# Four-stage graph network on one core: coefficients on GpSimd and ScalarE, last gathers taken by group, feed-forward interleaved with its transposes, normalisation scaling on ScalarE

**Profile.** One profiled execution on the slowest core, in us unless ns is written; L12 is line 12 of the kernel. 1 busy time (PEld: TensorE's weight loads), 2 busy tenths in 40 slices (PEclk: granted clock), 3 DMA queues, 4 the chain that ended last, 5 costly groups with the idle time before them and its releaser, 6 DMA issues.

```text
span 3012.7 us, 43859 instructions
## 1 busy us (share of the span) xinstructions
PE 1973.6 (66%) x15969; PEld 1452.5 (48%) x15969; DVE 2323.8 (77%) x4243; ACT 701.8 (23%) x1392; POOL 1235.6 (41%) x1034
## 2 busy tenths in 40 slices
PE   3664999998979663333333333333368499989992
PEld 2543555555546442332323322222346398889882
DVE  7888655214999848888888888888643999999994
ACT  2212344101037310111111111111113244434440
POOL 0002000230004017777777777777763000007993
PEclk8885999997989855555555555555568699999996
DMA  2001211141311014555555555455530000000001
GB/s 47 0 1 44 79 78 77 50 177 65 154 39 45 8 43 136 155 149 155 148 148 151 150 149 155 143 150 146 148 95 6 1 2 2 2 2 24 2 2 43
DMA packets 156714, 238.73 MB, mean 79 GB/s; under 512 B 68034, under 2 KB 85076, under 8 KB 154125
## 3 DMA queue, kind: packets, MB, share of 16 engines
q10 hardware_dynamic: 58176, 105.93, 10.9%
q0 software_dynamic: 32576, 59.60, 8.3%
q1 hardware_dynamic: 65805, 71.03, 7.0%
HBM read 152.80 MB, written 83.65 MB: 78 GB/s over the span
## 4 chain that ended last, share of the span: by engine, by line
PE 36%; POOL 29%; DVE 17%; issue 12%; DMA 4%; ACT 1%; POOLq 0%; SPq 0%; ACTq 0%; DVEq 0%
POOL shared L629 21%; POOL T L657 8%; PE bank L814 7%; PE bank L1076 5%; PE bank L1069 4%; PE bank L938 4%; PE bank L817 3%; DVE sort_memory L1527 3%; DVE sort_memory L1528 2%; PE bank L790 2%; DMA shared<-table,idx 2%; PE bank L713 2%; PE bank L715 1%; DMA idx<-m_dram 1%; PE bank L1052 1%
## 5 line engine op out<-in xcount | busy, mean ns | idle before, releaser
L629 POOL DMA_INDIRECT shared<-table,idx x808 | 814.0, 1007 | 407.9 <-issue 236.8
L897 PE MATMUL bank<-ident,shared 128*128 128x128 f32 x808 | 225.2, 434 | 666.6 <-DMA shared<-table,idx 666.6
L657 POOL DMA_INDIRECT T<-row_scan,last_row x50 | 259.8, 5196 | 727.8 <-DMA row_scan<-T 713.2
L897 PEld LDWEIGHTS bank<-ident,shared 128*128 128x128 f32 x808 | 144.5, 217 | 747.2 <-DMA shared<-table,idx 743.4
L1803 DVE TENSOR_TENSOR_SCAN shared<-shared,bank 128x512 f32<-128x512 f32 x202 | 258.5, 1280 | 171.1 <-PE bank L897 106.0
L1076 PE MATMUL bank<-shared,R 128*128 128x216 f32 (+1 forms) x1500 | 344.3, 360 | 0.0
L1256 ACT ACTIVATE shared<-bank 128x512 f32<-128x512 f32 x202 | 120.7, 597 | 944.8 <-PE bank L905 943.2
L2023 DVE TENSOR_TENSOR R<-R,doubled_memory 99x1368 bf16<-99x1368 bf16 x350 | 300.5, 859 | 0.0
L1069 PE MATMUL bank<-R 99*128 99x75 bf16 x6300 | 279.7, 200 | 24.8 <-issue 14.4
L1069 PEld LDWEIGHTS bank<-R 99*128 99x128 bf16 x6300 | 256.2, 99 | 73.8 <-issue 47.7
L1352 ACT ACTIVATE shared<-bank 128x450 f32<-128x450 f32 x350 | 195.9, 563 | 297.7 <-PE bank L1069 296.2
(11 more groups left out here) (370 smaller groups left out, 3132.8 us busy)
## 6 DMA issues: line engine op xcount, KB each, us to landing
shared<-restart_max ACTq DMA_DIRECT2D x202, 256.0 KB, 3.7
scan<-shared ACTq DMA_DIRECT2D x202, 256.0 KB, 3.3
shared<-count_dram SPq DMA_DIRECT2D x10, 2812.5 KB, 9.8
count_dram<-shared SPq DMA_DIRECT2D x7, 2812.5 KB, 8.5
shared<-table,idx POOLq DMA_INDIRECT x808, 3.4
idx<-m_dram SPq DMA_DIRECT2D x202, 2.0 KB
T<-keep_rows SPq DMA_DIRECT2D x2, 1575.0 KB, 6.9
row_scan<-T SPq DMA_DIRECT2D x12, 256.0 KB, 3.5
```

Source lines behind the costliest of these rows:

```text
L629: pool.indirect_dma_start(rows[:, s, j, :], None, table_dram, bass.IndirectOffsetOnAxis(ap=idx[s][:, j:j + 1], axis=0))\
L657: pool.indirect_dma_start(whole_rows[:, t, :], None, row_scan, bass.IndirectOffsetOnAxis(ap=last_row[:, t:t + 1], axis=0))\
L897: mm = pe.transpose(bank[s][:, j:512:4], rows[:, s, j, :], ident[:, :])
```

**Old kernel.**

| | us |
|---|---|
| median of 3 runs | 3013.02 |
| lowest, highest | 3009.45, 3013.31 |
| the profiled execution's own time | 3014.52 |
| its span in the trace | 3012.7 |
| busy: TensorE, VectorE, GpSimd, ScalarE | 1973.6, 2323.8, 1235.6, 701.8 |
| GpSimd's 25 last row gathers, first issue to the start of the last | 2733.13 to 2968.31 |

**Task.**

```python
def _layer(h, nbrs, Wr, Wi, br, bi, tr, ti, ebr, ebi):      # layer 0, twice; degree 66 for every node
    h = crelu(h @ W.T + b)
    w = _evolution_row(deg, tr, ti)                          # w[0], w[1], ... from a closed form of t
    out = w[0] * h
    for k in range(deg):
        out = out + w[1 + k] * h[nbrs[:, k]]
    return out + eb
...
def _L1_gnn_ref(...):                                        # graph convolution, relu, LayerNorm(gamma, beta), + x
...
def _L2_gnn_ref(...):
    h = x @ W_in_w + W_in_b
    max_diff = segment_max(h[src] - h[dst], dst)             # a gather of every edge's row
    h = concat([h, max_diff]) @ W_upd_w + W_upd_b
    h = h @ W_out_w + W_out_b
    x = layer_norm(x + h, ln1_g, ln1_b)
    f = gelu(x @ ffn1_w + ffn1_b) @ ffn2_w + ffn2_b
    return layer_norm(x + f, ln2_g, ln2_b)
...
def _L3_gnn_ref(...):                                        # out[col] * norm, summed by row, weighted edges
...
x = _layernorm(x + _L0_gnn_ref(...)); x = _layernorm(x + _L1_gnn_ref(...))
x = _layernorm(x + _L2_gnn_ref(...)); x = _layernorm(x + _L3_gnn_ref(...))
```

**Modification.**

1. **Start.** The scalars of layer 0's coefficients (about 45 small instructions) go from VectorE to GpSimd, and the 14 matrices made from them go from VectorE to ScalarE, after its first layer's evictions.
2. **End of the sort.** The neighbour codes are made ahead of the row tests and of the wait for `node_last`; the DMA of the chunks is issued before that of `node_last`.
3. **Norms.** In the two norms with a residual (`plus`), all 25 tiles are scaled on ScalarE, while VectorE applies gain, shift and residual by group; in the last norm ScalarE scales two tiles of each of the first six groups.
4. **Feed-forward.** Instead of all transposes of the normed rows and those of the first weights, then all groups' feed-forward, the order goes transposes 0, hidden 0, transposes 1, then hidden g+1, transposes g+2, second product g. The wait for stored scans and the root of the degrees move.
5. **Last aggregation.** The last 25 gathers have a semaphore for each group; the two operations over all 25 tiles become one instruction a tile, issued group by group behind the differences.

```diff
+            pool_steps = [0]
+            def pool_do(ins):
+                pool_steps[0] += 1
+                ins.then_inc(pool_step, 1)
+                pool.wait_ge(pool_step, pool_steps[0])
...
+            pool.wait_ge(loaded["t"], 64)
+            pool_do(pool.tensor_scalar(s_(ARG), tv[:, 0:2], root, None, ALU.mult))
...
+            pool_do(pool.tensor_scalar(s_(TMP + 2), s_(W1I), -1.0, None, ALU.mult))
+            pool.nop().then_inc(coefs_known, 1)
...
-            pe.wait_ge(coef_ready, 1)
+            pe.wait_ge(coef_ready, 14)
...
+            act.wait_ge(coefs_known, 1)
+            for l in range(2):
+                for c, w in enumerate((W1R, W1I, TMP + 2, W1R, W0R, W0I, TMP)):
+                    act.activation(coef[l][:, c, :], ident[:, :], ACT.Copy, scale=sc[:, w + l:w + l + 1]).then_inc(coef_ready, 1)
...
-            dve.wait_ge(loaded["t"], 64)
-            step(dve.tensor_scalar(s_(ARG), tv[:, 0:2], root, None, ALU.mult))
...
-            for l in range(2):
-                for c, w in enumerate((W1R, W1I, TMP + 2, W1R, W0R, W0I, TMP)):
-                    step(dve.tensor_scalar(coef[l][:, c, :], ident[:, :], sc[:, w + l:w + l + 1], None, ALU.mult))
-            dve.memset(above[:, :], 0).then_inc(coef_ready, 1)
+            step(dve.memset(above[:, :], 0))
...
# end of the sort, VectorE (the same instructions, in this order now)
             dve.tensor_tensor(keep_f[:, 1:SF], node_f[:, 1:SF], node_f[:, 0:SF - 1], ALU.is_equal).then_inc(dve_step, 1)
             dve.wait_ge(chunks_loaded, 16)
...
                 dve.tensor_scalar(v, v, float(r * T), None, ALU.add).then_inc(codes_ready, 1)
+            dve.wait_ge(v_ready, VJ["firsts", 0] + 1)
+            dve.tensor_tensor(row_tests, ..., nodes_of(P), ALU.is_le).then_inc(v_taken, 1)
...
+            dve.wait_ge(last_loaded, 16)
+            dve.tensor_tensor(keep_f[:, 0:1], node_f[:, 0:1], node_last[:, :], ALU.is_equal).then_inc(dve_step, 1)
...
+            dve.tensor_scalar(restart_f, keep_f, -NEG, NEG, ALU.mult, ALU.add).then_inc(list_ready, 1)
...
# ScalarE's part of the norms
+            def normalize_tiles(source, target, shared=False):
+                scaled_by[0] += 1
+                act.wait_ge(scales_ready, scaled_by[0])
+                for g in range(G - 1 if shared else G):
+                    for t in tiles(g)[2:4] if shared else tiles(g):
+                        normed_tile = act.activation(target[:, t, :], source[:, t, :], ACT.Identity, bias=st[:, 4, t:t + 1],
+                                                     scale=st[:, 1, t:t + 1])
+                    normed_tile.then_inc(tiles_normed, 1)
...
# layer_norm on VectorE
+                if plus is not None or shared:
+                    dve.scalar_tensor_tensor(st[:, 4, :], st[:, 0, :], -1.0, st[:, 1, :], ALU.mult, ALU.mult).then_inc(scales_ready, 1)
                 for g in range(G):
-                    for t in tiles(g):
+                    if plus is not None:
+                        by_act[0] += 1
+                        dve.wait_ge(tiles_normed, by_act[0])
+                    own = tiles(g) if not shared or g == G - 1 else tiles(g)[0:2]
+                    for t in own if plus is None else ():
                         last = dve.tensor_scalar(target[:, t, :], source[:, t, :], st[:, 0, t:t + 1], st[:, 1, t:t + 1],
                                                  ALU.subtract, ALU.mult)
...
+                    if shared and g < G - 1:
+                        by_act[0] += 1
+                        step(last)
+                        dve.wait_ge(tiles_normed, by_act[0])
+                        last = dve.memset(mark[:, :], 0.0)
...
# feed-forward, TensorE
-            turn_weights("w0", weights_stage[0], whole_weights_loaded, 16)
             pe.wait_ge(loaded["ffn"], 32)
+            turn_normed(0)
             hidden(0)
+            turn_normed(1)
             for g in range(G):
                 if g + 1 < G:
                     hidden(g + 1)
+                if g + 2 < G:
+                    turn_normed(g + 2)
+                if g == W0_AFTER:
+                    turn_weights("w0", weights_stage[0], whole_weights_loaded, 16)
                 pe.wait_ge(a_taken, AJ["ffn1", g, FFN // P - 1] + 1)
...
# last aggregation, VectorE
-            def add_whole_rows(n):
-                dve.wait_ge(whole_landed, 16 * T * (n + 1))
-                step(dve.tensor_tensor(whole_rows, whole_rows, per_node(row_of[:, 3, :]), ALU.mult))
-                step(dve.tensor_tensor(whole_rows, whole_rows, R2[:, :, :], ALU.add))
-                step(dve.memset(T4[:, N:NP], 0.0))
-            add_whole_rows(1)
+            step(dve.memset(T4[:, N:NP], 0.0))
             for a, b, groups in ((0, split_at, WG + split_at // WRC + 1), (split_at, N, 2 * WG)):
                 dve.wait_ge(wz_taken, groups)
                 dve.tensor_tensor(T4[:, a:b], T3[:, a + 1:b + 1], T3[:, a:b], ALU.subtract).then_inc(differences, 1)
             for g in range(G):
+                dve.wait_ge(node_rows_landed[g], 2 * 16 * len(tiles(g)))
+                for t in tiles(g):
+                    last = dve.scalar_tensor_tensor(whole_rows[:, t, :], whole_rows[:, t, :], row_of[:, 3, t:t + 1],
+                                                    R2[:, t, :], ALU.mult, ALU.add)
+                step(last)
                 take(("agg3", g), lambda b: dve.tensor_tensor(grows(R3, g), b, grows(whole_rows, g), ALU.add))
...
-            layer_norm(R3, X, x_next)
+            layer_norm(R3, X, x_next, shared=True)
```

More of the change, by code:

```diff
@@ L88 @@
 FREE_CHUNKS = 8
+W0_AFTER = 1
 BETWEEN = [[j for j in range(SORTED_FIRST, len(STAGES)) if (sum(WORK[:j]) - DONE) * (CHUNKS - FREE_CHUNKS) // (sum(WORK) - DONE) == c]
@@ L309, in gnn_kernel @@
         ajobs += [("mdT", 0)] + [job for g in range(G) for job in ([("mdT", g + 1)] if g + 1 < G else []) + [("uT", g)]]
-        ajobs += [("yT", g) for g in range(G)]
-        ajobs += [("w0", j) for j in range(-(-MT // 4))]
-        ajobs += [("ffn1", g, c) for g in range(G) for c in range(FFN // P)]
+        ajobs += [("yT", 0)] + [("ffn1", 0, c) for c in range(FFN // P)] + [("yT", 1)]
+        for g in range(G):
+            ajobs += [("ffn1", g + 1, c) for c in range(FFN // P)] if g + 1 < G else []
+            ajobs += [("yT", g + 2)] if g + 2 < G else []
+            ajobs += [("w0", j) for j in range(-(-MT // 4))] if g == W0_AFTER else []
         ajobs += [("w1", j) for j in range(-(-MT // 4))]
@@ L352, in gnn_kernel @@
         dve_step = sem("dve_step")
+        pool_step, coefs_known = sem("pool_step"), sem("coefs_known")
         keys_sorted, keys_turned, uppers_held = sem("keys_sorted"), sem("keys_turned"), sem("uppers_held")
@@ L415, in gnn_kernel @@
         table_stored = sem("table_stored")
-        ends_landed = [sem(f"ends_landed{g}") for g in range(G)]
+        node_rows_landed = [sem(f"node_rows_landed{g}") for g in range(G)]
         x_next = sem("x_next")
@@ L420, in gnn_kernel @@
         var_ready, std_ready = sem("var_ready"), sem("std_ready")
+        scales_ready, tiles_normed = sem("scales_ready"), sem("tiles_normed")
         out_stored = sem("out_stored")
@@ L458, in _ @@
             sp.dma_start(first_dram, firsts[:, :]).then_inc(firsts_stored, 16)
+            sp.wait_ge(neighbours_stored, 16)
+            sp.dma_start(chunk_nbr[0:MP, :].rearrange("p (t e) -> p t e", t=MT),
+                         m_dram[0:CHUNKS0 * CE].rearrange("(t p e) -> p t e", p=MP, e=CE)).then_inc(chunks_loaded, 16)
             sp.wait_ge(nodes_stored, 16)
@@ L461, in _ @@
                          allow_slow_non_contiguous=True).then_inc(last_loaded, 16)
-            sp.wait_ge(neighbours_stored, 16)
-            sp.dma_start(chunk_nbr[0:MP, :].rearrange("p (t e) -> p t e", t=MT),
-                         m_dram[0:CHUNKS0 * CE].rearrange("(t p e) -> p t e", p=MP, e=CE)).then_inc(chunks_loaded, 16)
             sp.wait_ge(list_ready, 3)
@@ L606, in _, with s_ @@
             pool.tensor_copy(iota_bf[:, :], iota_f[:, :]).then_inc(consts_ready, 1)
+            pool_steps = [0]
[3 more added lines that the diff above has]
+                pool.wait_ge(pool_step, pool_steps[0])
+            def s_(c, n=2):
+                return sc[:, c:c + n]
+            root = float(LEAVES) ** 0.5
+            pool.wait_ge(loaded["t"], 64)
+            pool_do(pool.tensor_scalar(s_(ARG), tv[:, 0:2], root, None, ALU.mult))
@@ new lines, in _ @@
+            pool_do(pool.tensor_scalar(s_(ARG + 2), s_(ARG), PI / 2, None, ALU.add))
+            pool_do(pool.tensor_scalar(s_(B_), tv[:, 2:4], root, None, ALU.mult))
+            pool_do(pool.tensor_scalar(s_(TMP, 4), s_(ARG, 4), 1.0 / (2 * PI), None, ALU.mult))
+            pool_do(pool.tensor_copy(sci[:, :], s_(TMP, 4)))
+            pool_do(pool.tensor_copy(s_(TMP, 4), sci[:, :]))
+            pool_do(pool.tensor_scalar(s_(MAG, 4), s_(TMP, 4), TWO_PI_HI, None, ALU.mult))
```

(100 more changed lines are left out.)

**Predicted.** The prediction took the stages to run one after another, with VectorE or TensorE alone carrying the chain where the change acts. Savings of 14 - 1 + 11 + 7.5 + 24 + 1.5 = 57 us gave 2956 us, range 2944 to 2970 us.

**Effect.** The kernel now needs 1.8% less time.

The changed kernel takes 2956.43 us (median of 4 runs, 2953.81 to 2958.68) against 3012.73 us for the kernel before, here over 4 runs: a ratio of 0.9816, 95% interval 0.9802 to 0.9829, 56.3 us less. Its profiled execution has a span of 2956.1 us against 3012.7 us.

What follows compares the result with a forecast made beforehand.

Steps and rivals of the forecast that it cites:

- End: Last aggregation: VectorE starts by group near 2951 us instead of idling for all 25 gathers; scaling starts 24 us earlier.
- Start: Ahead of the sort: VectorE waits for edges landing near 10 us, so the sort starts near 15 us, 14 us less.
- Feed-forward: TensorE's feed-forward: second group's product starts about 15 us earlier, some 7.5 us of transposes come back; 7.5 us less.
- Two norms: Norms with a residual: VectorE loses 1.11 us of scaling a group, less ScalarE's first group; 5.5 us each, 11 us.
- End of the sort: Codes come earlier, but ScalarE still waits for the list now finished after the row tests; plus 1 us.
- Sharing the last norm: Last norm: sharing it gives 1.5 us.
- The way to the other side: Counting stage: TensorE's granted clock share falls over a tenth; with late coefficients, about 3020 us; chance of slower 0.03.

**Why the prediction came out near, and which steps of it missed.**

The forecast was 2956 us with 2944 to 2970; measured were 2956.43 us. The main cause is as forecast: five savings in stages that run one after another, each on the engine that carried the chain there, so that they add. The largest is the end. VectorE now adds the last gathered rows group by group while GpSimd still gathers, instead of idling 32.79 us for all 25 gathers; by the traces 23.2 us. With the wait for all gathers put back alone the kernel took 2974.16 us, and the end of it took 21.3 us longer. That the total lies within 1 us of the forecast is luck: one term was 3.7 us too small and the five others together 4.0 us too favourable.

- **End, 24 us forecast, 23.2 us measured.** The forecast had the groups start at 2951 us in the times of the kernel before. They start at 2917.99 us, which is 2950.8 us in those times, as the last gathers resume 32.8 us earlier. The 4 us a group were right too (3.98). The traces add one wait for rows (0.93 us) that was not forecast.
- **Start, 14 us forecast, 13.2 us measured.** The edges were taken to land near 10 us; VectorE gets them at 11.25 us. With the coefficients put back on VectorE the kernel took 2969.1 us, 12.7 us more, so the sort passes on all that it gains at its start. The moved work is in time: GpSimd had the scalars ready at about 34 us and ScalarE the matrices at 47 us, and TensorE, which waits for them ahead of the first turning of the keys, had nothing to turn until 53.5 us.
- **Feed-forward, 7.5 us forecast, 11.2 us measured.** This is the step that was mis-sized. It said that the second group's product starts 15 us earlier (14.0 us, counted from the norm's variance) and that 7.5 us of transposes come back in between. They came back as 2.8 us. The forecast doesn't say how it came to 7.5 us, but that is what the transposes behind the first group's take in the trace before, three times 1.12 us, 2.15 us and 1.96 us for the weights. There TensorE had a granted clock of 0.50, the 1.2 GHz level, while it worked 1.1 us and idled 1.4 us in turn behind the norm. Inside the stream of products the clock is 1.00, the 2.4 GHz level, four transposes take 0.60 us, and a group with them takes 10.01 us (2269.64 to 2279.65) where one without took 9.57 us.
- **What the forecast left out of that stretch.** In the kernel before, ScalarE stood at the root of the degrees until the whole norm was done and held TensorE's banks (rows of the kernel before):

```profile
2270.55 0.22 ACT L1314 ACTIVATE nv<-nv 128x25 f32<-128x25 f32 x1 [17.78 <-DVE nv L1991]
...
2271.41 2.15 PE L697 MATMUL bank<-ident,R 128*128 128x128 f32 x9 [6.83 <-ACT T L1121]
```

  With the old order put back alone the stretch from the norm's variance to the next one is 81.6 us against 73.5 us, so the order gives 8.1 us; with the root put back too it is 83.7 us, another 2.1 us. The last 1.0 us up to the 84.7 us of before is open, and smaller than the 1.3 us by which this stretch differs between traces of the new order (73.0 to 74.3 us).
- **Two norms, 11 us forecast, 10.2 us measured** (5.4 and 4.8). With the scaling back on VectorE these stretches are 10.8 us longer. Layer 2's norm now carries the reciprocal of the degrees' root, which the change moved there: 0.57 us, from 2327.78 us to the statistics at 2328.35 us.
- **End of the sort, 1 us lost forecast, 1.6 us measured.** The forecast named the reason in part: ScalarE's evictions wait for the list of segment starts, which VectorE now finishes behind the row tests. What ends the stretch is the store of that same list. With the old order put back alone the stretch is 19.2 us instead of 20.7 us.
- **Sharing the last norm, 1.5 us forecast, 0.5 us measured.** The last store is issued 5.5 us after the first scaling and not 6.7 us, but the span ends 4.5 us after that issue, where it ended 3.8 us after it. So 1.2 us were saved up to that issue and 0.7 us of them lost behind it; this stands on the traces alone, as no run put the sharing back.
- **The way to the other side,** a lower clock in the counting stage, didn't happen: over its first 429 us the granted clock is 0.97 in both traces.

In a norm with a residual ScalarE scales 25 tiles in 9.73 us, 0.389 us each, where VectorE needed 1.11 us for four. The move pays because ScalarE was idle there and, at 1.6 us for four tiles, stays ahead of VectorE's other three operations, which take 2.06 us a group. From the figures of the Trainium skill, ScalarE: Activation LUTs, "What ACT_TABLE_LOAD costs", an instruction with two per-partition operands comes to about 0.39 us for 128 elements once neighbours overlap (an estimate). The trace agrees.

**What to carry to other kernels.**

Where one engine idles for the last of many small transfers, give each group its own semaphore and put the group's work behind it: 3.98 us of work a group beside 5 us of gathers hid nearly all of the wait. A duration is a price only in the stage that it was read in, so read the granted clock over the rows before TensorE's work is moved: four transposes cost 1.12 us in the sparse stretch and 0.60 us in the dense one. In an in-order program look for another chain's wait (here one small root) ahead of evictions, as it can hold the banks of an engine that has nothing to do with it.

**What the runs showed of the hardware.**

- **GpSimd beside VectorE.** The scalars took GpSimd 0.19 to 0.26 us each from the second to the one at 16.00 us, ahead of the sort, and up to 0.62 us once the sort ran, whose exchanges take 0.63 us (timeline of GpSimd, changed kernel):

```profile
13.38 0.22 POOL L627 TENSOR_SCALAR sc<-sc 128x2 f32<-128x2 f32 x1
...
31.61 0.59 POOL L666 TENSOR_SCALAR sc<-sc 128x2 f32<-128x2 f32 x1
```

  The same shows on a gather: the first one behind the one-hots took 2.63 us beside a difference of 2.83 us, where it took 0.96 us in the kernel before, with VectorE idle. It ended 0.82 us after the difference. Beside the group work, whose instructions take 0.2 to 0.7 us each, gathers took 0.94 to 1.11 us. The slower scalars and this gather fit the Trainium skill, SBUF — State Buffer, "SBUF: two separate sides", by which the two engines share a pair of ports that one of them holds for a whole instruction. No run here removed VectorE's instruction to prove it.
- **One gather of 206 us.** The first of the last 25 gathers starts at 2700.35 us and lasts 206.10 us, until 0.84 us after the end of VectorE's last one-hots; before it lasted 206.16 us, also until 0.84 us after them. Of the other 24, all but the first take 0.94 to 1.11 us. The traces show that the two go together, and no run tried to part them.

```profile
2700.35 206.10 POOL L722 DMA_INDIRECT T<-row_scan,last_row  x1 [420.60 <-DMA row_scan<-T]
```

- **A product that catches the rise of the clock.** The first group's product of 128 x 512 took 5.66 us and the second's 3.70 us: the granted clock was 0.64 over the first and 1.00 over the second. That makes 9.36 us. With the old order put back the first two took 8.14 us together, and 7.48 us in the kernel before, so a part of what an earlier start gains is paid back there.
